# Routing of the mixture blocks, chunk by chunk, and a dispatch that splits whole chunks

**Profile.** One profiled execution on the slowest core, in us unless ns is written; L12 is line 12 of the kernel. 1 busy time (PEld: TensorE's weight loads), 2 busy tenths in 40 slices (PEclk: granted clock), 3 DMA queues, 4 the chain that ended last, 5 costly groups with the idle time before them and its releaser, 6 DMA issues. The chain is left out here.

```text
span 1755.7 us, 25929 instructions
## 1 busy us (share of the span) xinstructions
PE 1352.0 (77%) x8410; PEld 658.6 (38%) x8411; DVE 1160.9 (66%) x2117; ACT 793.6 (45%) x1612; POOL 286.3 (16%) x478
## 2 busy tenths in 40 slices
PE   5889836799999999999999678989841667566456
PEld 5556623112221222121121265666631353435425
DVE  5534467899999999999998255434468455126763
ACT  2212225288888888888888422322220122111202
POOL 0514413121022003100000004204401300010030
PEclk9989969599999999999999868999955879566578
DMA  6101122011122111122110064001110000000001
GB/s 214 40 27 47 42 69 28 10 23 23 23 26 26 25 24 23 23 26 27 25 24 5 4 188 126 19 19 45 42 52 10 1 4 6 1 0 2 0 10 49
DMA packets 53981, 60.50 MB, mean 34 GB/s; under 512 B 14513, under 2 KB 42385, under 8 KB 52593
## 3 DMA queue, kind: packets, MB, share of 16 engines
q1 hardware_dynamic: 49520, 50.12, 13.8%
q0 software_dynamic: 4352, 8.99, 1.5%
HBM read 32.00 MB, written 16.40 MB: 28 GB/s over the span
## 5 line engine op out<-in xcount | busy, mean ns | idle before, releaser
L1294 DVE TENSOR_REDUCE at_negm<-at_ps_s 128x1 f32<-128x1024 f32 x512 | 605.7, 1220 | 44.5 <-PE at_ps_s L1338 37.3
L1323 ACT ACTIVATE at_pT<-at_ps_p 128x512 f32<-128x512 f32 x1024 | 536.0, 603 | 101.6 <-PE at_ps_p L1351 101.5
L1338 PE MATMUL at_ps_s<-a_KT,a_QT 48*128 48x512 bf16 x1024 | 344.7, 396 | 5.6 <-DVE at_negm L1294 3.0
L1351 PE MATMUL at_ps_p<-a_QT,a_KT 50*128 50x512 bf16 x1024 | 315.6, 385 | 35.3 <-ACT at_pT L1323 29.5
L1372 PE MATMUL at_ps_o<-at_pT,a_vx 128*9 128x512 f32 x2048 | 269.3, 598 | 21.0 <-ACT at_oT L1311 21.0
L1351 PEld LDWEIGHTS at_ps_p<-a_QT,a_KT 50*128 50x128 bf16 x1024 | 76.2, 94 | 360.0 <-ACT at_pT L1323 332.5
L1338 PEld LDWEIGHTS at_ps_s<-a_KT,a_QT 48*128 48x128 bf16 x1024 | 75.2, 94 | 92.1 <-DVE at_negm L1294 70.1
L1263 POOL TENSOR_TENSOR at_mp<-at_negm,g_zero 128x16 bf16<-128x16 f32 x32 | 6.9, 215 | 598.3 <-DVE at_negm L1294 443.3
L2236 DVE RECIPROCAL sc_sq<-sc_sq 128x128 f32<-128x128 f32 (+11 forms) x27 | 20.3, 751 | 74.5 <-ACT sc_sq L2206 74.5
L1372 PEld LDWEIGHTS at_ps_o<-at_pT,a_vx 128*9 128x9 f32 x2048 | 31.4, 88 | 81.9 <-issue 43.0
L841 DVE TENSOR_TENSOR fax_gu<-fax_ps_b,fax_sg 128x352 f32<-128x352 f32 x36 | 18.9, 524 | 60.6 <-ACT fax_sg L817 60.6
(11 more groups left out here) (467 smaller groups left out, 2315.2 us busy)
## 6 DMA issues: line engine op xcount, KB each, us to landing
g_xwgu<-xwgu SPq DMA_DIRECT2D x4, 1536.0 KB, 26.2
Hs<-fill SPq DMA_DIRECT2D x2, 2600.0 KB, 10.6
a_QT<-a_parts SPq DMA_DIRECT2D x64, 48.0 KB
a_KT<-a_parts SPq DMA_DIRECT2D x64, 48.0 KB
g_xwd<-xwd SPq DMA_DIRECT2D x4, 768.0 KB, 29.4
g_w<-w SPq DMA_DIRECT2D x2, 1232.0 KB, 15.0
fax_hs<-Hs SPq DMA_DIRECT2D x18, 130.0 KB
fbx_hs<-Hs SPq DMA_DIRECT2D x18, 130.0 KB, 2.2
```

What stands on the lines that cost most here:

```text
L1294: nc.vector.tensor_reduce(out=negm[:, u, at:at + 1], in_=ps_s[:, h, :], axis=AX.X, op=ALU.max, negate=True).then_inc(s_mx, 1)
L1323: nc.scalar.activation(pT[:, (PT_ * i + s) % 3 * 4 + n, :], ps_p[:, k % SLOTS, :], ACT.Exp, scale=SCALE).then_inc(s_e, 1)
L1338: mm = nc.tensor.matmul(ps_s[:, h, half * CW:(half + 1) * CW], QT[r, i % RING, t * P:(t + 1) * P], KT[r, i % RING, half * CW:(half + 1) * ...
L1351: nc.tensor.matmul(ps_p[:, k % SLOTS, :], KT[r, i % RING, s * P:(s + 1) * P], QT[r, i % RING, half * CW:(half + 1) * CW], start=True, stop ...
```

**Old kernel.**

- median of 3 runs: 1756.19 us
- the profiled execution, its own time: 1757.46 us
- its span in the profile: 1755.7 us
- PE (TensorE matmul) busy: 1352.0 us, 77%
- DVE (VectorE) busy: 1160.9 us, 66%
- ACT (ScalarE) busy: 793.6 us, 45%
- POOL (GpSimd) busy: 286.3 us, 16%

**Task.**

```python
x = x + 0.5 * _L1_ffn_ref(_layernorm(x), gate_w, w_gate, w_up, w_down)

NUM_EXPERTS, TOP_K, HIDDEN, INTER, CAPACITY = 64, 8, 128, 96, 32
logits = (x @ gate_w.T).astype(jnp.float32)
probs = jax.nn.softmax(logits, axis=-1)
topk_p, topk_i = jax.lax.top_k(probs, TOP_K)
topk_p = topk_p / jnp.sum(topk_p, axis=-1, keepdims=True)
flat_e = topk_i.reshape(-1)
onehot = jax.nn.one_hot(flat_e, NUM_EXPERTS, dtype=jnp.int32)
pos_all = jnp.cumsum(onehot, axis=0) - 1
pos = jnp.take_along_axis(pos_all, flat_e[:, None], axis=1)[:, 0]
dispatch = dispatch.at[flat_e, pos].set(x_rep, mode='drop')   # beyond CAPACITY: dropped
g = jax.nn.silu(jnp.einsum('ech,eih->eci', dispatch, w_gate))
u = jnp.einsum('ech,eih->eci', dispatch, w_up)
y = jnp.einsum('eci,ehi->ech', g * u, w_down)
w = topk_p.reshape(-1) * (pos < CAPACITY)
out = (y_tok * w[:, None]).reshape(T, TOP_K, H).sum(axis=1)
```

**Modification.** Route works in one pipeline over the 8 chunks. Layer norm is one Identity activation per tile on ScalarE, x * rstd + shift, written to H directly. For each chunk VectorE takes the negated row maximum from PSUM, ScalarE makes exp(logit - maximum) tile by tile from PSUM, and VectorE picks the top 8 and the mask from that, without the division by the row sum, which the later division by the sum of the top 8 cancels. TensorE counts within a chunk, and adds -1000 for each chosen expert by a product with a scaled identity; VectorE adds a running base of counts, which starts at 1000, from chunk to chunk. GpSimd scales the weights two chunks at a time. In dispatch the rows of a whole chunk are split at once: ScalarE makes two of the bf16 parts, VectorE the two remainders. In the diff below the removed lines of route and the semaphores' allocations are left out.

```diff
@@ -1477,167 +1477,207 @@
     st = ExitStack()
     with st:
         m = Pool_(nc, st, sems, tag)
...
+        eps = m.sb("eps", [P, 1])
+        std = m.sb("std", [P, TILES])
+        rstd = m.sb("rstd", [P, TILES])
+        shift = m.sb("shift", [P, TILES])
+        hT = m.sb("hT", [P, 2, CW])
+        top = m.sb("top", [P, TILES])
+        v8 = m.sb("v8", [P, TILES, TOPK])
         row = m.sb("row", [P, TILES])
...
         r8 = m.sb("r8", [P, TILES])
         mask = m.sb("mask", [P, TILES, EX], BF16)
...
+        far = m.sb("far", [P, P], BF16)
+        base = m.sb("base", [P, CHUNKS + 1, EX])
         low = m.sb("low", [P, CHUNKS])
         open_ = m.sb("open", [P, CHUNKS])
         cnt = m.sb("cnt", [P, 1])
...
+        ps_tr = m.ps("ps_tr", [P, 2, CW])
+        ps_lg = m.ps("ps_lg", [P, 2, CW])
+        ps_c = m.ps("ps_c", [P, 2, CW])
...
         block = st.enter_context(nc.Block())
+        def tiles(c):
+            return slice(c * CT, (c + 1) * CT)
         @block.vector
         def _(dve):
...
+            nc.vector.memset(eps[:, :], LN_EPS).then_inc(s_eps, 1)
+            nc.vector.memset(base[:, 0, :], FAR).then_inc(s_z, 1)
+            nc.vector.tensor_scalar_mul(far[:, :], ident[:, :], -FAR).then_inc(s_far, 1)
+            dve.wait_ge(s_std, 1)
+            nc.vector.reciprocal(rstd[:, :], std[:, :]).then_inc(s_rstd, 1)
+            dve.wait_ge(s_rstd, 1)
+            nc.vector.scalar_tensor_tensor(out=shift[:, :], in0=K["mv"][:, :, 0], scalar=-1.0, in1=rstd[:, :],
+                                           op0=ALU.mult, op1=ALU.mult).then_inc(s_shift, 1)
+            def highest(c):
                 dve.wait_ge(s_lg, c + 1)
...
+                nc.vector.tensor_reduce(out=top[:, tiles(c)],
+                                        in_=ps_lg[:, c % 2, 0:CT * EX].rearrange("p (t e) -> p t e", e=EX),
+                                        axis=AX.X, op=ALU.max, negate=True).then_inc(s_top, 1)
+            def pick(c):
+                dve.wait_ge(s_ex, (c + 1) * CT)
+                for t in range(c * CT, (c + 1) * CT):
+                    nc.vector.max(v8[:, t, :], wt[:, t, :]).then_inc(s_v8, 1)
+                dve.wait_ge(s_v8, (c + 1) * CT)
+                for t in range(c * CT, (c + 1) * CT):
+                    nc.vector.match_replace(out=pos[:, t, :], in_to_replace=v8[:, t, :], in_values=wt[:, t, :],
+                                            imm_value=-1.0).then_inc(s_rest, 1)
+                dve.wait_ge(s_rest, (c + 1) * CT)
+                nc.vector.tensor_scalar(out=mask[:, tiles(c), :], in0=pos[:, tiles(c), :], scalar1=0.0, scalar2=None,
                                         op0=ALU.is_lt).then_inc(s_mk, 1)
...
+                if c % 2:
+                    two = slice((c - 1) * CT, (c + 1) * CT)
+                    nc.vector.tensor_reduce(out=row[:, two], in_=v8[:, two, :], axis=AX.X, op=ALU.add
+                                            ).then_inc(s_row, 1)
+                    dve.wait_ge(s_row, c // 2 + 1)
+                    nc.vector.reciprocal(r8[:, two], row[:, two]).then_inc(s_r8, 1)
+            def place(c):
+                dve.wait_ge(s_c, c + 1)
+                if c:
+                    dve.wait_ge(s_b, c)
+                else:
+                    dve.wait_ge(s_z, 1)
+                nc.vector.tensor_tensor(out=base[:, c + 1, :], in0=ps_c[:, c % 2, CT * EX:CT * EX + EX],
+                                        in1=base[:, c, :], op=ALU.add).then_inc(s_b, 1)
+                dve.wait_ge(s_mk, c + 1)
+                nc.vector.tensor_tensor(out=pos[:, tiles(c), :],
+                                        in0=ps_c[:, c % 2, 0:CT * EX].rearrange("p (t e) -> p t e", e=EX),
+                                        in1=bcast(base[:, c, :], 1, CT), op=ALU.add).then_inc(s_pos, 1)
+            for c in range(CHUNKS):
+                highest(c)
+                if c:
+                    pick(c - 1)
+                if c >= 2:
+                    place(c - 2)
+            pick(CHUNKS - 1)
+            place(CHUNKS - 2)
+            dve.wait_ge(s_b, CHUNKS - 1)
+            nc.vector.tensor_reduce(out=low[:, :], in_=base[:, 0:CHUNKS, :], axis=AX.X, op=ALU.min).then_inc(s_n, 1)
             dve.wait_ge(s_n, 1)
...
+            nc.vector.tensor_scalar(out=open_[:, :], in0=low[:, :], scalar1=CAP + FAR, scalar2=None, op0=ALU.is_lt
+                                    ).then_inc(s_n, 1)
+            dve.wait_ge(s_n, 2)
+            nc.vector.tensor_reduce(out=cnt[:, :], in_=open_[:, :], axis=AX.X, op=ALU.add).then_inc(s_n, 1)
+            dve.wait_ge(s_n, 3)
             nc.vector.tensor_copy(nact[:, :], cnt[:, :])
...
+            place(CHUNKS - 1)
         @block.gpsimd
         def _(pool):
...
+            for k in range(CHUNKS // 2):
+                two = slice(2 * k * CT, (2 * k + 2) * CT)
+                pool.wait_ge(s_r8, k + 1)
+                pool.wait_ge(s_rest, (2 * k + 2) * CT)
+                nc.gpsimd.tensor_tensor(out=wt[:, two, :], in0=wt[:, two, :], in1=bcast(r8[:, two], 2, EX),
+                                        op=ALU.mult)
         @block.scalar
         def _(act):
...
+            act.wait_ge(s_eps, 1)
+            nc.scalar.activation(std[:, :], K["mv"][:, :, 1], ACT.Sqrt, bias=eps[:, 0:1]).then_inc(s_std, 1)
+            def norm(c):
+                for t in range(c * CT, (c + 1) * CT):
+                    nc.scalar.activation(H[:, t, :], X[:, t, :], ACT.Identity, bias=shift[:, t:t + 1],
+                                         scale=rstd[:, t:t + 1]).then_inc(s_h, 1)
+            def turned(c):
+                act.wait_ge(s_tr, c + 1)
+                if c >= 2:
+                    act.wait_ge(s_lg, c - 1)
+                nc.scalar.activation(hT[:, c % 2, :], ps_tr[:, c % 2, :], ACT.Copy).then_inc(s_hT, 1)
+            def exps(c):
+                act.wait_ge(s_top, c + 1)
+                for j in range(CT):
+                    t = c * CT + j
+                    nc.scalar.activation(wt[:, t, :], ps_lg[:, c % 2, j * EX:(j + 1) * EX], ACT.Exp,
+                                         bias=top[:, t:t + 1]).then_inc(s_ex, 1)
+            act.wait_ge(s_shift, 1)
+            norm(0)
+            norm(1)
+            turned(0)
+            for c in range(CHUNKS):
+                if c + 2 < CHUNKS:
+                    norm(c + 2)
+                if c + 1 < CHUNKS:
+                    turned(c + 1)
+                exps(c)
         @block.tensor
         def _(pe):
...
+            def turn(c):
+                pe.wait_ge(s_h, (c + 1) * CT)
+                if c >= 2:
+                    pe.wait_ge(s_hT, c - 1)
+                for j in range(CT):
+                    last = nc.tensor.transpose(ps_tr[:, c % 2, j * P:(j + 1) * P], H[:, c * CT + j, :], ident[:, :])
+                last.then_inc(s_tr, 1)
+            def logits(c):
+                pe.wait_ge(s_hT, c + 1)
+                if c >= 2:
+                    pe.wait_ge(s_ex, (c - 1) * CT)
+                for j in range(CT):
+                    last = nc.tensor.matmul(ps_lg[:, c % 2, j * EX:(j + 1) * EX], hT[:, c % 2, j * P:(j + 1) * P],
                                             M["wr"][:, :], start=True, stop=True)
                 last.then_inc(s_lg, 1)
...
+            def counts(c):
+                t, u = c * CT, c % 2
+                pe.wait_ge(s_mk, c + 1)
+                if c >= 2:
+                    pe.wait_ge(s_pos, c - 1)
+                at = ps_c[:, u, 0:CT * EX].rearrange("p (t e) -> p t e", e=EX)
+                nc.tensor.matmul(at, far[:, :], mask[:, t:t + CT, :], start=True, stop=False, skip_group_check=True)
+                nc.tensor.matmul(at, K["triub"][:, :], mask[:, t:t + CT, :], start=False, stop=False,
+                                 skip_group_check=True)
+                for j in range(1, CT):
+                    nc.tensor.matmul(at[:, j:CT, :], K["onesb"][:, :], mask[:, t:t + CT - j, :], start=False,
+                                     stop=(j == CT - 1), skip_group_check=True)
+                for j in range(CT):
+                    last = nc.tensor.matmul(ps_c[:, u, CT * EX:CT * EX + EX], K["onesb"][:, :], mask[:, t + j, :],
+                                            start=(j == 0), stop=(j == CT - 1), skip_group_check=True)
+                last.then_inc(s_c, 1)
+            turn(0)
+            pe.wait_ge(s_far, 1)
             for c in range(CHUNKS):
...
+                if c + 1 < CHUNKS:
+                    turn(c + 1)
+                logits(c)
+                if c >= 2:
+                    counts(c - 2)
+            counts(CHUNKS - 2)
+            counts(CHUNKS - 1)
 def stage_dispatch(nc, sems, tag, K, S):
@@ -1651,7 +1691,7 @@
         m = Pool_(nc, st, sems, tag)
         hc = m.sb("hc", [P, CT, D])
         hp = m.sb("hp", [P, 3, CT, D], BF16)
-        r = m.sb("r", [P, 2, D])
+        r = m.sb("r", [P, CT, D])
         wc = m.sb("wc", [P, CT, EX])
         wp = m.sb("wp", [P, 3, CT, EX], BF16)
```

(85 more changed lines are left out.)

**After the run.** Run time went down by 2.9%.

The changed kernel takes 1702.24 us (median of 4 runs, 1699.78 to 1714.24) for 1755.58 us before: a ratio of 0.9711, 95% interval 0.9665 to 0.9758, 53.3 us less by the medians. The prediction was 1707 us (1693 to 1726).

The account below looks back on a forecast made before the run. The prediction took route and dispatch to lie wholly on the critical path, twice, with TensorE pacing the new route loop; 2 x (22 + 2.5) = 49 us less gave 1707 us, range 1693 to 1726.

Parts of the forecast that it names:

- The forecast of both routes, 22 us less each: Route, run twice: each falls from 60.8 us to 39, or 22 less.
- moving the second half into the loop: First route: the 35.1 us after the last router product, VectorE alone working through all tiles, go into the chunk loop.
- TensorE sets the pace, 3.8 us a chunk: Route's chunk loop: TensorE keeps its 2.55 us and gains the counts and new products, for a period of about 3.8 us.
- VectorE, at some 3.3: Route's chunk loop: VectorE's 4.4 us per chunk at most, less removed passes and norm, leaves some 3.3, below TensorE.
- The 2.55 us that the prediction gave the loop before: Old route's loop over chunks: a period of 2.55 us, which TensorE nearly fills.
- 3 us of filling: Start of the new route: 3 us to fill the pipeline, beside 30 us for eight chunks.
- 6 us behind the last: End of the new route: 6 us behind the last product for exp, top 8, mask, counts, nact and positions.
- near 3 us: Route's chunk loop: ScalarE gets twelve-odd short activations per chunk, near 3 us.
- Dispatch: 2 to 3 us less in each block: Dispatch, first matmul to eviction: 18.4 us for four tiles becomes about 14, starting later; 2 to 3 us less per block.
- some 2: Dispatch: with the parts there at once, the matmuls start some 2 us later.
- The way to the other side: Route: engine hand-offs, including table reloads, stretch the period past 7 us; route 65 us, time about 1762; slower, chance 0.02.

**Why the prediction was right, and what it had wrong.**

**The main cause.** The largest part of the gain comes from VectorE's load in route, which the change halves: 46.2 us busy in a route before, 23.2 after. The next comes from letting what is left overlap with the loop over chunks, and a little from dispatch. With the new instructions kept but exp, top 8, mask and positions held back until the loop was done, the kernel took 1722.2 us, for 1756.7 before on the same chip, and 1702.2 with the whole change, for 1755.6 before: 34.5 us of 53.3 stayed without that overlap. The traces of the stages give the shares more exactly, since stretches that no run changed differ by some us (from the first combine to the second route it is 211.7 us before, 216.1 in the held-back kernel). Both routes together take 121.8 us before, 89.7 held back and 69.8 with the change. So 19.9 us need the overlap, and 32.1 do not.

Of those 32.1, 26.7 lie behind the two loops, and there they are VectorE's lighter work. In the first route the stretch fell from 35.0 to 21.6 us with VectorE's busy time from 33.0 to 19.5, and VectorE was idle there for 2 us in both kernels; in the second it fell from 35.0 to 21.7. The loops themselves gave the other 5.5, of which 4.4 in the second route, where TensorE's granted clock was 0.59 for 0.50 before; what part of this the lighter work has was not tested. Dispatch is 5.0 us shorter in the traces, and with the old dispatch under the new route they took 5.7 us more and the kernel 1707.2 us.

These shares hold in the order in which they were tried. No run overlapped VectorE's old load. Its 46.2 and 46.5 us a route are a floor for that, so overlap alone could have given 29 us in both routes at most. An estimate is some 19 us: with the norm alone put back on VectorE a route was 5.6 and 4.3 us longer than VectorE's work in it, and with the old load it would then take about 52 and 51 us.

- **The forecast of both routes, 22 us less each, was right in kind and a little short.** They became 25.6 and 26.4 us shorter, 35.6 and 34.2 us for 61.2 and 60.6. The prediction put it all down to moving the second half into the loop and took the lighter work only as the condition under which VectorE stays below TensorE. The runs showed the work to be the larger part (26.7 us for 19.9), and that it counts in the pipeline too: with each chunk's row sum, its reciprocal and the multiplication by it put back, 8.1 us of work a route, each route grew by 7.5 us and the kernel took 1715.8 us.

- **The step that failed: TensorE sets the pace, 3.8 us a chunk, and VectorE, at some 3.3, hides below it.** Measured were 2.79 us a chunk from the third row maximum on, set by VectorE, which is busy 19.9 of the last 20.8 us of the route. The 3.8 was not a bad figure for a TensorE chunk at the clock of before: from the transposes of one chunk, through its product and the counts, to the next transposes it took 3.48 us at the granted clock of 0.50 (the 1.2 GHz level). But the prediction took the lower level for the whole loop, and here the level rose. After TensorE had run from 1303.57 us with no wait, the router product fell from 1.81 us to 1.00 and 1.10, and from 1308.0 to 1322.5 us the granted clock was 0.97 (the 2.4 GHz level); in the rows below stand stretch, length, busy us and instructions of TensorE, its weight loads, VectorE, ScalarE and GpSimd, granted clock and DMA:

```profile
1303.50:1308.00 4.50, 4.43 (x26) 4.30 (x27) 2.83 (x23) 4.50 (x17) 0.00 (x0) 0.50 0.01 4
1308.00:1322.50 14.50, 10.03 (x98) 8.88 (x98) 13.86 (x90) 10.62 (x36) 3.13 (x3) 0.97 0.00 1
```

TensorE has little room all the same: with the router product made twice it had 10.6 us more to do in a route, and 7.7 of them showed (1716.8 us). The 2.55 us that the prediction gave the loop before is the distance of its last two router products alone; the two ahead of them are 2.68 apart (1313.41 and 1316.09).

- **What the wrong period cost.** The prediction had 3 us of filling, eight chunks of 3.8 and 6 us behind the last: the last row maximum 33.4 us after the route's start, and 39 in all. Measured were the last maximum at 28.4 us and 7.2 us from there. Five chunks at 2.79 us for 3.8 take 5.0 us off, and the end gives 1.2 back. The fill was longer than forecast (the first maximum at 8.3 us for 6.8), but by the third maximum the two agree.

- **The step that was missing: ScalarE sets the first 14 us.** The prediction left ScalarE out as "near 3 us" a chunk. The figure was right: four norms, a copy and four exps take 1.65, 0.60 and 0.93 us. What it missed is how much of this comes before VectorE can start. The third row maximum, from which VectorE runs with hardly a gap, came 14.4 us after the route's start. The forecast puts it there too (3 us and three chunks of 3.8), but through TensorE, so that it agrees is luck; in the trace ScalarE was busy 13.8 of the first 14.5 us, with twenty norms of 0.50 us, three copies, two table loads of 1.28 us and the first exponentials, and TensorE only 9.0. With the norm back on VectorE that head was 5.0 us shorter and the rest 7.3 longer, 1706.3 us in all. So moving the norm to ScalarE is worth a few us net, not the 9.0 us of work that it takes off VectorE in a route.

- **ScalarE's short activations** could have been priced: the norm of a 128 x 128 tile took 498 ns, the exp of 128 x 64 took 325. The Trainium skill, "ScalarE: Activation LUTs", section "What ACT_TABLE_LOAD costs", gives 280 ns and 0.833 ns an element with a per-partition bias, and about 93 ns more for a second such operand. As an estimate from that page this is 480 and 333 ns, and this case's trace agrees within 4%.

- **Dispatch: 2 to 3 us less in each block, forecast and found.** The traces have 3.2 and 1.8 us, and the old dispatch under the new route cost 5.0 us in both together. The parts are all there later than the first tile's were before (the first matmul 7.75 us into the stage for 6.90, 0.85 us later where the forecast said some 2). The four tiles then take 14.3 us for 18.4 in the first block, and 13.7 for 16.3 in the second; the forecast took the first block's 18.4 for both. In the first block, before, the third tile's matmuls waited 2.8 us for GpSimd and then took 4.27 us, at a granted clock of 0.64, for the 2.75 of the tiles beside it; after the change no matmul waits for GpSimd.

```profile
1373.61 4.27 PE L1753 MATMUL mad_ps_x<-mad_oh,mad_hp 128*128 128x512 bf16 x12 [2.83 <-POOL mad_hp L1696]
```

- **The way to the other side did not come about.** It was a table loaded anew whenever ScalarE changes between norm and exp, at 1.28 us. In the first route the trace has one load ahead of the square root and one at the first exp, and none behind it in the loop. The Trainium skill, "ScalarE: Activation LUTs", section "Table sets: the hidden batching unit", says that cheap functions such as copy and identity are in every set; the trace agrees. (With a route of 65 us the prediction's own figures give about 1760 us, not 1762: 8.4 us more in the routes and 5 less in dispatch.)

**What to carry to other kernels.**

Before crediting a pipeline with a gain, add up the busy time that the change takes off the engine that fills the stretch; here that was worth more than the overlap, 27 us for 20. A pipeline over few chunks has a head and a body, and different engines can set them: look for the engine that is busy from the start to the point where the last engine runs without a gap, and price both. Work moved off a full engine is worth its length only if the engine that takes it over is not full at another point of the same stage.

**What the runs showed of the hardware that was not expected.**

The same loop ran at either level of TensorE's clock. In the changed kernel's first route the granted clock was 0.97 from 1308.0 to 1322.5 us. With the router product made twice TensorE was busy 14.50 of 14.50 us from 1303.0 to 1317.5, and the clock was 0.50 there; it was 0.94 in the 12.5 us behind that. With the norm on VectorE it was 0.50 from 1302 to 1326 us, with TensorE busy 20.97 of 24.00 us. What decides when it rises stays open. One difference of the last run is that TensorE waited for the norm ahead of two chunks' transposes, 0.7 us each time, here for the second:

```profile
1316.90 1.12 PE L1638 MATMUL mar_ps_tr<-g_ident,mae_H 128*128 128x128 f32 x4 [0.73 <-DVE mae_H L1533]
```

VectorE and GpSimd slowed each other. In the dispatch of before, VectorE splits the weights while GpSimd splits the rows:

```profile
1361.26 0.46 POOL L1694 TENSOR_TENSOR mad_hp<-mad_r,g_zero 128x128 bf16<-128x128 f32 x1
1361.50 0.37 DVE L1719 CAST mad_wp<-mad_wr 128x256 bf16<-128x256 f32 x1
1361.80 0.43 POOL L1695 TENSOR_TENSOR mad_r<-mad_r,mad_hp 128x128 f32<-128x128 f32 x1
1361.90 0.60 DVE L1720 TENSOR_TENSOR mad_wr<-mad_wr,mad_wp 128x256 f32<-128x256 f32 x1
...
1363.16 2.29 DVE L1712 TENSOR_TENSOR mad_oh<-ma_pos,g_iota 128x2048 bf16<-128x2048 f32 x1 [0.24 <-DVE mad_wp L1722]
...
1363.32 2.41 POOL L1693 TENSOR_TENSOR mad_r<-mad_hc,mad_hp 128x128 f32<-128x128 f32 x1
```

The same two VectorE operations with GpSimd at rest, in the changed kernel:

```profile
1333.19 0.29 DVE L1756 CAST mad_wp<-mad_wr 128x256 bf16<-128x256 f32 x1
1333.51 0.43 DVE L1757 TENSOR_TENSOR mad_wr<-mad_wr,mad_wp 128x256 f32<-128x256 f32 x1
```

They take 0.37 and 0.60 us beside GpSimd, 0.29 and 0.43 alone. And a GpSimd subtraction that takes 0.43 us takes 2.41 when VectorE's 2.29 us one-hot build has begun before it. The Trainium skill, "SBUF — State Buffer", section "Who interferes with whom", says that the two engines share a pair of memory ports as an exclusive lock, and that a VectorE instruction with two inputs in SBUF contends there with a GpSimd instruction that reads SBUF. The one-hot build has two such inputs, and the stretched subtraction agrees. So GpSimd's parts arrived late partly because VectorE was building the one-hot matrix for the next tile at the same time.
